# Raw x is transposed and the layernorm of the first attention moved into the weights and the evictions

### What does this kernel compute?

```python
def _layernorm(x, axis=-1, eps=1e-05):
    m = jnp.mean(x, axis=axis, keepdims=True)
    v = jnp.var(x, axis=axis, keepdims=True)
    return (x - m) / jnp.sqrt(v + eps)

def _L0_attn_ref(x, w_qkv, w_proj, b_proj):            # 8 heads of 32
    qkv = (x @ w_qkv.T).reshape(B, N, 3, C)
    q, k = relu(heads(q)), relu(heads(k))
    vk = einsum('bhen,bhdn->bhed', v_with_a_row_of_ones, k)
    out = einsum('bhed,bhdn->bhen', vk, q)
    out = out[:, :, :-1] / (out[:, :, -1:] + EPS)
    return out @ w_proj.T + b_proj

x = x + _L0_attn_ref(_layernorm(x), ...)
x = x + _L0_ffn_ref(_layernorm(x), ...)     # two experts, a gate picks one
x = x + _L1_attn_ref(_layernorm(x), ...)    # 16 heads of 128
x = x + _L1_ffn_ref(_layernorm(x), ...)     # ternary weights, gelu
```

### Which lines change?

Raw x is transposed, without waiting for its normalization. The mean is taken out of wk and wq instead: a product of each with I - 1/C (item `wc`, float32, left in a PSUM bank, from which high and low parts are made). The factor 1/std is applied by ScalarE where K and q leave PSUM, one tile at a time because the scale is a column; K is written twice, as the high part and in place in PSUM. x comes in one transfer of 1 MB behind wk rather than in four. The identity is made on the chip. X now has x's rows as the stationary operand, so it gives what the four xk transposes gave, and those are gone. The column sums are 16 matmuls of ones against K's parts rather than a column copied out and turned by two transposes. Five of the heat items (3, 7, 8, 9, 11) are no longer in the order. All four orders differ.

```diff
 PE_ORDER = """
-heat.0 heat.4 heat.11 T.0.0 heat.3 T.0.1 K.0 q.0 T.0.2 K.1 X.0 T.0.3 K.2 X.1 K.3 q.1 X.2 X.3 ks q.2 xk q.3 vk OT.0 M
-OT.1 heat.9 pr.0 pr.1 heat.8 OT.2 heat.7 pr.2 T.1.0 T.1.1 OT.3 H.0.0 pr.3 H.0.1 H.0.2 T.1.2 H.0.3 H.1.0 H.1.1 H.1.2
...
-Y.3.1 G.0 G.1 RW.0 RW.1 G.2 G.3 RW.2 kb.0 kb.1 kb.2 s.0 s.1 heat.10 RW.3 t.0 t.1 U.0 U.1 o.0 o.1 heat.1 T.3.0 heat.5
-T.3.1 heat.2 h3.0 h3.1 h3.2 h3.3 y3.0 y3.1 y3.2 y3.3
+heat.0 wc.wk T.0.0 T.0.1 heat.4 K.0 wc.wq T.0.2 T.0.3 K.1 q.0 ks.0 K.2 q.1 ks.1 K.3 q.2 ks.2 X.0 ks.3 X.1 X.2 X.3 q.3
+vk OT.0 OT.1 M OT.2 pr.0 pr.1 pr.2 OT.3 T.1.0 T.1.1 pr.3 H.0.0 H.0.1 H.0.2 T.1.2 H.0.3 H.1.0 H.1.1 H.1.2 T.1.3 H.1.3
...
+G.1 RW.0 G.2 G.3 RW.1 kb.0 kb.1 RW.2 kb.2 s.0 s.1 heat.10 RW.3 t.0 t.1 U.0 U.1 o.0 o.1 heat.1 heat.5 T.3.0 T.3.1
+heat.2 h3.0 h3.1 h3.2 h3.3 y3.0 y3.1 y3.2 y3.3
 ACT_ORDER (its end)
-N.2.1 W.wo1 H.3.3 R.2.1 vt.1 N.2.2 R.2.2 N.2.3 R.2.3 W.wo2 evG sx s.0 s.1 t.0 evR t.1 U.0 U.1 pre.gelu N.3.0 T.3.0
-N.3.1 T.3.1 h3.0 h3.1 h3.2 h3.3
+R.2.1 vt.0 H.3.3 W.wo2 N.2.2 vt.1 R.2.2 N.2.3 R.2.3 evG sx s.0 s.1 t.0 t.1 evR U.0 U.1 N.3.0 T.3.0 N.3.1 T.3.1 h3.0
+pre.gelu h3.1 h3.2 h3.3

-            load_x(0)
             load("wk", wk)
-            sp.dma_start(cols[:], columns).then_inc(cols_in, 16)
-            for p in range(1, PAIRS):
-                load_x(p)
+            sp.dma_start(x[:], x_in).then_inc(x_in_s, 16)
             load("wq", wq)
+            sp.dma_start(cols[:], columns[:, P:]).then_inc(cols_in, 16)
...
-            nc.scalar.activation(ones[:], onesf[:], ACT.Copy).then_inc(ones_set, 1)      # ScalarE
+            nc.vector.tensor_copy(ones[:], onesf[:]).then_inc(ones_set, 1)               # VectorE
...
                 elif kind == "K":                                                        # ScalarE
+                    act.wait_ge(rstd_ready, norm(0, p) + 1)
                     act.wait_ge(k_filled, p + 1)
-                    nc.scalar.activation(Kh[:, ts, :], ps[:, p % 2, :].rearrange("p (t c) -> p t c", t=2),
-                                         ACT.Relu).then_inc(k_hi, 1)
+                    for i in range(2):
+                        tile_rstd, bank = rstd[:, norm(0, p) % 4, i:i + 1], ps[:, p % 2, i * C:(i + 1) * C]
+                        nc.scalar.activation(Kh[:, 2 * p + i, :], bank, ACT.Relu, scale=tile_rstd)
+                        last = nc.scalar.activation(bank, bank, ACT.Relu, scale=tile_rstd)
+                    last.then_inc(k_hi, 1)
...
-                    if kind == "T":                                                      # TensorE
+                    if kind == "T" and at[0] == 0:
+                        pe.wait_ge(x_in_s, 16)
+                        src = x[:, 2 * at[1]:2 * at[1] + 2, :]
+                    elif kind == "T":
                         pe.wait_ge(xn_ready, norm(*at) + 1)
...
+                elif kind == "wc":
+                    k, = at
+                    pe.wait_ge(centre_set, 2)
+                    pe.wait_ge(w_in[k], 16)
+                    for i in range(CH):
+                        last = product(centred_bank(k)[:, i, :],
+                                       [(centre[:, 0 if c == i else 1, :], raw[k][:, c, :]) for c in range(CH)])
+                    last.then_inc(centred[k], 1)
+                elif kind == "ks":
+                    p, = at
+                    pe.wait_ge(w_lo["wk"], 1)
+                    pe.wait_ge(k_hi, p + 1)
+                    for part in (Kh, Kl):
+                        if part is Kl:
+                            pe.wait_ge(k_lo, p + 1)
+                        for t in (2 * p, 2 * p + 1):
+                            last = mm(ps[:, 5, 0:C], ones[:], part[:, t, :], start=(part is Kh and t == 0),
+                                      stop=(part is Kl and t == TB - 1))
+                    last.then_inc(krow_filled, 1)
```

More of the change, by code:

```diff
@@ L71 @@
+vk OT.0 OT.1 M OT.2 pr.0 pr.1 pr.2 OT.3 T.1.0 T.1.1 pr.3 H.0.0 H.0.1 H.0.2 T.1.2 H.0.3 H.1.0 H.1.1 H.1.2 T.1.3 H.1.3
+Y.0.0 Y.0.1 H.2.0 H.2.1 H.2.2 Y.1.0 Y.1.1 fs H.2.3 H.3.0 ws H.3.1 H.3.2 vt.0 Y.2.0 H.3.3 Y.2.1 Y.3.0 Y.3.1 G.0 vt.1
+G.1 RW.0 G.2 G.3 RW.1 kb.0 kb.1 RW.2 kb.2 s.0 s.1 heat.10 RW.3 t.0 t.1 U.0 U.1 o.0 o.1 heat.1 heat.5 T.3.0 T.3.1
+heat.2 h3.0 h3.1 h3.2 h3.3 y3.0 y3.1 y3.2 y3.3
 """
 ACT_ORDER = """
-W.wk T.0.0 W.wq pre.gelu T.0.1 K.0 R.0.0 R.0.1 T.0.2 K.1 T.0.3 R.0.3 W.w0a K.2 W.w1a R.0.2 q.0 K.3 W.w1b kx q.1 xk q.2
@@ L74 @@
-q.3 fa.0 OT.0 M W.w0b OT.1 OT.2 N.1.0 N.1.1 T.1.0 T.1.1 OT.3 H.0.0 N.1.2 H.0.1 H.0.2 H.0.3 N.1.3 fa.1 T.1.2 H.1.0
-H.1.1 H.1.2 fa.2 T.1.3 W.wo3 H.1.3 fa.3 H.2.0 H.2.1 W.wo0 H.2.2 W.k H.2.3 pre.exp ws H.3.0 H.3.1 vt.0 H.3.2 R.2.0
-N.2.1 W.wo1 H.3.3 R.2.1 vt.1 N.2.2 R.2.2 N.2.3 R.2.3 W.wo2 evG sx s.0 s.1 t.0 evR t.1 U.0 U.1 pre.gelu N.3.0 T.3.0
-N.3.1 T.3.1 h3.0 h3.1 h3.2 h3.3
+pre.gelu T.0.0 W.wk T.0.1 K.0 W.wq R.0.0 T.0.2 T.0.3 K.1 q.0 K.2 R.0.1 q.1 K.3 R.0.2 q.2 R.0.3 W.w0a xk q.3 OT.0 OT.1
+M W.w1a W.w1b OT.2 W.w0b fa.0 N.1.0 OT.3 N.1.1 T.1.0 T.1.1 H.0.0 N.1.2 H.0.1 T.1.2 H.0.2 fa.1 H.0.3 N.1.3 H.1.0 H.1.1
@@ L82 @@
[L82 to L85, removed]
+S.0.0 T.0.0 lW.wk S.0.1 N.0.0 S.0.2 T.0.1 lW.wq K.0 T.0.2 S.0.3 N.0.1 N.0.2 T.0.3 K.1 K.2 lR.0.0 N.0.3 K.3 lD.0 nd.0
@@ new lines @@
+lD.1 lN.0 nd.1 xk lD.2 nd.2 vk lD.3 M nd.3 pr.0 S.1.0 pr.1 S.1.1 pr.2 T.1.0 T.1.1 S.1.2 pr.3 lW.w0b.0 S.1.3 lW.w1a.1
+lH.0.0 lH.0.1 mk.0 lH.0.2 mk.1 lH.0.3 lH.1.0 mk.2 T.1.2 mb.0 Y.0.0 lH.1.1 T.1.3 mb.1 lH.1.2 lH.1.3 lH.2.0 mb.2 Y.0.1
+Y.1.0 S.2.0 lH.2.1 lH.2.2 N.2.0 lH.2.3 Y.1.1 fs S.2.1 ft.0 mk.3 lH.3.0 lH.3.1 Y.2.0 lH.3.2 lW.wo3 lH.3.3 mb.3 Y.2.1
+Y.3.0 S.2.2 Y.3.1 S.2.3 lR.2.2 lR.2.3 ft.1 evG kb.0 ft.2 lsx ft.3 kb.1 kb.2 s.0 s.1 p.0 ft.4 p.1 evR pb.0 pb.1 wb.0
+ft.5 wb.1 o.0 S.3.0 o.1 S.3.1 T.3.0 T.3.1 ft.6 ft.7 h3.0 lg.0 h3.1 lg.1 h3.2 lg.2 h3.3 lg.3 y3.3
@@ L91 @@
+lW.k.0 lR.2.0 S.2.2 B.2.0 S.2.3 lW.wo1 lW.wo2 S.3.0 S.3.1 B.3.0
 """
@@ L100 @@
 PE_PLAN, ACT_PLAN, DVE_PLAN, POOL_PLAN = (stages(o) for o in (PE_ORDER, ACT_ORDER, DVE_ORDER, POOL_ORDER))
-TURNS = ("T", "OT", "xk")
+TURNS = ("T", "OT")
 SPLIT_TURNS = ("T",)
@@ L147, in transformer @@
         xTh, xTl = place("xTh", [P, CH, T], F32R, top), place("xTl", [P, CH, T], F32R, top)
-        NCOL = 2 * P + 2 * FT + F1T + QH
+        NCOL = P + 2 * FT + F1T + QH
         cols = place("cols", [P, NCOL], F32, top)
+        identity = place("identity", [P, P], F32, top)
         NROW = 7 * C + QH * D1
@@ L176, in transformer @@
         at_, parts = 0, {}
-        for n, w in (("ident", P), ("block", P), ("b0a", FT), ("b1a", FT), ("fb1", F1T), ("bq", QH)):
+        for n, w in (("block", P), ("b0a", FT), ("b1a", FT), ("fb1", F1T), ("bq", QH)):
             parts[n] = cols[:, at_:at_ + w]
             at_ += w
-        ident = parts["ident"]
+        ident = identity[:]
         row = {n: rowc[:, i * C:(i + 1) * C] for i, n in enumerate(("bproj", "b0b", "b1b", "bo", "fb2", "g0", "g1"))}
@@ L209, in transformer @@
             raw[k] = place(f"{k}_raw", [P, CH, C], F32, lin)
[L210 to L211 removed]
+        Kh, Kl = place("Kh", [P, TB, C], F32R, lin), place("Kl", [P, TB, C], F32R, lin)
         XK = place("XK", [P, CH, C], F32, lin)
[L213 removed]
+        centre = place("centre", [P, 2, P], F32, lin)
         Q = place("Q", [P, TB, C], F32, lin)
@@ L234, in transformer @@
         ps = ctx.enter_context(nc.psum_tensor("ps", [P, 8, 512], F32))
-        x_in_s = [sem(f"x_loaded{p}") for p in range(PAIRS)]
+        x_in_s, ident_set = sem("x_loaded"), sem("identity_set")
         cols_in, rows_in = sem("columns_loaded"), sem("rows_loaded")
@@ L254, in transformer @@
         q_filled, q_act = sem("q_filled"), sem("q_activated")
-        kcol_ready, krow_filled = sem("kcol_ready"), sem("krow_filled")
+        krow_filled = sem("krow_filled")
         qk_ready = [sem(f"qk_ready{p}") for p in range(PAIRS)]
         den_ready, m_filled, m_ready = sem("den_ready"), sem("m_filled"), sem("m_ready")
-        kx_filled, kx_copied = sem("kx_filled"), sem("kx_copied")
+        kx_filled, xk_ready = sem("kx_filled"), sem("xk_ready")
+        centre_set = sem("centre_set")
+        centred = {k: sem(f"centred_{k}") for k in ("wk", "wq")}
         vk_filled, bd_done = sem("vk_filled"), sem("bd_done")
@@ L329, in slot, with centred_bank @@
             return norm(k, p) % XSLOTS
+        def centred_bank(k):
+            return ps[:, {"wk": 5, "wq": 4}[k], :].rearrange("p (c n) -> p c n", c=CH)
         def pair(p):
@@ L346, in low_weight @@
                 eng.wait_ge(w_hi[k], 1)
-                m = [raw[k][:], f32(wh[k][:]), wl[k][:]]
+                m = [centred_bank(k) if k in centred else raw[k][:], f32(wh[k][:]), wl[k][:]]
                 if half:
@@ L378, in normal_rows @@
                 k2, p2 = NORMS[n - XSLOTS]
-                if k2 != 2:
+                if k2 in (1, 3):
                     eng.wait_ge(xT_filled, turn(("T", k2, p2)) + 1)
@@ L409, in products @@
         def products(eng, p):
-            eng.wait_ge(krow_filled, 1)
```

(113 more changed lines are left out.)

24 lines of the change are left out of this document (6 added, 18 removed).

### What did one profiled run look like?

One profiled execution on the slowest core, in us unless ns is written; L12 is line 12 of the kernel. 1 busy time (PEld: TensorE's weight loads), 2 busy tenths in 40 slices (PEclk: granted clock), 3 DMA queues, 4 the chain that ended last, 5 costly groups with the idle time before them and its releaser, 6 DMA issues.

```text
span 149.4 us, 2474 instructions; the slowest of 8 cores (146.2 to 149.4 us)
## 1 busy us (share of the span) xinstructions
PE 136.7 (91%) x832; PEld 119.8 (80%) x832; DVE 95.4 (64%) x243; ACT 75.1 (50%) x135; POOL 69.1 (46%) x87
## 2 busy tenths in 40 slices
PE   3994999999999799999899999999997999985992
PEld 3782999989887588899599799999785887864892
DVE  1238793339773969379938987667215398974682
ACT  4106457826608478997860999200472004734440
POOL 1105268860799595601995430899924000037100
PEclk9999599999999999999999999999999999999999
DMA  3899699810000019990000000000000000000002
GB/s 62 147 196 383 212 334 302 352 53 0 2 4 0 0 44 316 317 362 22 0 4 0 0 2 0 4 0 0 0 0 4 0 0 0 0 0 0 2 4 70
DMA packets 3324, 11.96 MB, mean 80 GB/s; under 512 B 368, under 2 KB 752, under 8 KB 2800
## 3 DMA queue, kind: packets, MB, share of 16 engines
q1 hardware_dynamic: 3312, 11.81, 25.3%
HBM read 11.54 MB, written 0.26 MB: 79 GB/s over the span
## 4 chain that ended last, share of the span: by engine, by line
PE 75%; DVE 8%; DMA 6%; issue 4%; POOL 2%; ACT 1%; SPq 1%; DVEq 0%; ACTq 0%; POOLq 0%
PE ps L910 51%; PE ps L1094 8%; DMA x<-in_x 6%; PE ps L1078 4%; PE ps L976 4%; PE ps L949 3%; PE ps L1183 2%; PE ps L928 2%; DVE stats L690 1%; DVE x L756 1%; POOL rstd L502 1%; ACT xn L390 1%; DVE den L744 1%; DVE qk L415 1%; POOL shift L499 1%
## 5 line engine op out<-in xcount | busy, mean ns | idle before, releaser
L496 POOL TENSOR_SCALAR vare<-mv 128x2 f32<-128x2 f32 (+1 forms) x14 | 4.5, 323 | 37.8 <-DVE mv L695 37.4
L928 PE MATMUL ps<-ones 128*128 128x512 f32 x56 | 18.1, 468 | 2.4 <-ACT ones L528 2.4
L390 ACT ACTIVATE xn<-x,shift,rstd 128x256 f32<-128x256 f32 x16 | 8.9, 600 | 16.8 <-POOL shift L508 16.8
L928 PEld LDWEIGHTS ps<-ones 128*128 128x128 f32 x56 | 12.0, 226 | 4.8 <-ACT ones L528 2.4
L596 ACT ACTIVATE hh<-ps,cols 128x512 fp32r<-128x512 f32 x16 | 11.1, 697 | 9.0 <-PE ps L910 8.6
L522 POOL TENSOR_TENSOR x<-x,rowc 128x512 f32<-128x512 f32 x10 | 12.8, 1289 | 4.3 <-ACT xn L390 3.4
L690 DVE BATCH_NORM_STATS2 stats<-x 128x6 f32<-128x256 f32 x26 | 9.8, 416 | 6.4 <-DMA x<-in_x 6.2
L367 DVE TENSOR_TENSOR hl<-ps,hh 128x512 fp32r<-128x512 f32 x16 | 10.5, 684 | 3.8 <-ACT ps L597 2.4
L789 DVE SCALAR_TENSOR_TENSOR x<-ps,mask,x 128x256 f32<-128x256 f32 x16 | 7.0, 478 | 6.6 <-PE ps L910 6.6
L597 ACT ACTIVATE ps<-ps,cols 128x512 f32<-128x512 f32 x16 | 10.7, 669 | 0.0
L704 DVE TENSOR_TENSOR xTl<-ps,xTh 128x512 fp32r<-128x512 f32 (+1 forms) x10 | 6.3, 634 | 5.9 <-ACT xTh L558 5.9
(11 more groups left out here) (200 smaller groups left out, 448.9 us busy)
## 6 DMA issues: line engine op xcount, KB each, us to landing
wo_raw<-in_wo SPq DMA_DIRECT2D x1, 2048.0 KB, 9.7
rowc<-in_rows SPq DMA_DIRECT2D x1, 1152.0 KB, 12.1
x<-in_x SPq DMA_DIRECT2D x4, 256.0 KB, 9.3
f1raw<-in_f SPq DMA_DIRECT2D x1, 1024.0 KB, 18.2
f2raw<-in_f SPq DMA_DIRECT2D x1, 1024.0 KB, 21.2
w0a_raw<-in_w0a SPq DMA_DIRECT2D x1, 512.0 KB, 13.4
w0b_raw<-in_w0b SPq DMA_DIRECT2D x1, 512.0 KB, 13.9
w1a_raw<-in_w1a SPq DMA_DIRECT2D x1, 512.0 KB, 14.5
```

Source lines behind the costliest of these rows:

```text
L390: last = eng.activation(xn[:, slot(k, p), i, :], x[:, t, :], ACT.Identity, bias=shift[:, n % 4, i:i + 1], scale=rstd[:, n % 4, i:i + 1])
L928: mm(ps[:, 1 if at[0] in (6, 7, 8) else 0, :], ones[:], ones[:].rearrange("p (a n) -> p a n", a=1).to_broadcast([P, 4, P]), start=True, st ...
```

### How fast was the old version?

| | |
|---|---|
| time, median of 3 runs | 151.65 us (151.42 to 152.52) |
| span of the profiled execution | 149.4 us on its slowest core (cores 146.2 to 149.4) |
| TensorE (PE) busy | 136.7 us, 91% |
| VectorE (DVE) busy | 95.4 us, 64% |
| ScalarE (ACT) busy | 75.1 us, 50% |
| GpSimd (POOL) busy | 69.1 us, 46% |
| mean granted TensorE clock, 15 to 20 us | 0.66 of full speed, 1.00 in the other 5 us stretches up to 60 us |
| chain that ended last | PE 75%, DVE 8%, DMA 6%, issue 4% |

### What did the forecast say?

TensorE was taken to bound most of the kernel, behind a start that waits for x. The terms -1.0 -0.9 -0.9 -1.0 +1.0 +0.8 sum to -2.0, so 149.6 us, range 147.4 to 152.0.

### Did it help?

The kernel now needs 3.7% less time.

The kernel after takes 145.94 us in the median against 151.85 us for the kernel before, run beside it. The ratio is 0.963, with a 95% interval of 0.958 to 0.969. Of the four executions of the kernel after one took 156.58 us, with two cores at 0.87 of the full clock; such a slower state strikes single executions of several kernels here, the kernel before among them, and the ratios and intervals leave it out.

The account below looks back on a forecast made before the run.

Parts of the forecast that it names:

- the sum: Whole kernel: the forecast's gains and losses added up, -2.0 us, giving 149.6 us.
- the idle time ahead of RW.2: Second attention: 1.0 us of idle time, awaiting a low part of wo from GpSimd, would be filled with other products.
- the gelu table: Last stage: the table, now loaded at h3.0, takes 1.28 us, of which about 1.0 would show at the end.
- K would start at 12.3 us: Start: the single transfer of x lands near 10 us, so K starts 2.7 us earlier.
- BD: From K's start to the masking of vk: about 22.2 us of work plus some 1.5, so BD near 36, 1 us earlier.
- half of the lowered clock at the start: K.0 and q.0: 1.7 us gained if x comes early enough to avoid the low clock; half counted, 0.9.
- waits on ScalarE: From K to BD: some 1.5 us more for the clock or for ScalarE, whose K eviction grows to four instructions.
- The centring product: Between K's start and BD: four new centring matmuls, near 1.1 us.
- the column sums: Between K's start and BD: sixteen matmuls, 1.9 us.
- The heat matmuls (matmuls of ones that only keep TensorE busy) ahead of the projection: Ahead of the projection: this heat goes, gaining another 0.9 us.
- Dropping the heat between projection and the expert layer: Between the projection and H: the clock may drop, costing up to 1.7 us; half counted, 0.8.

Follow-up runs that it names:

- the new front and the old late orders: Kernel after with the kernel before's order behind the first projection product, and three heat items put back before the second layernorm's transposes: 153.30 us, ratio 1.009.

### Why the gain was more than twice the one predicted

**The main cause** is the new order of the work behind the first projection product, which the sum counted as nothing: 1.0 us gained in the idle time ahead of RW.2 (a product of the rows with wo in the second attention), 1.0 us lost to the gelu table. With that order alone, and the old products, the kernel takes 148.37 us against 151.78 (ratio 0.980, 0.969 to 0.990), which is 3.1 us of about 5.6 (0.963 of 151.85 us). The interval allows 1.6 to 4.7, so whether it is more than half is not settled. The other 2.5 us appear when the new handling of x and the dropped heat items are added to that order. They would be about 3.4 without the lowered clock that dropping the heat let in: with two heat items put back the kernel takes 144.62 us (0.957). Added to the old order the new handling of x makes the kernel slower (153.30 us, ratio 1.009, with the heat matmuls in place; 153.64 us without).

**Step by step, on the slowest core of each kernel (span 149.4 to 144.1 us).** The marks are the first product with wk (K), the fold with the projection (M), the first projection product (pr.0), the transpose of the second layernorm's third pair (T.1.2), the start of the second attention (G.0), its first scores (s.0), and the last product.

- *K would start at 12.3 us instead of 15.05, and BD (the masking of vk, right ahead of M) 1 us earlier, 1.9 if half of the lowered clock at the start is counted.* M starts 1.9 us earlier (37.48 to 35.56 us), so the total was right, but by luck. K starts at 11.45. From K to M the work grew: on cores at the full clock from 21.0 to 24.2 us, 3.2 us. The sum had 22.2 us of work there, and 1.5 for the clock or for waits on ScalarE. The centring product on the way takes 1.73 us by the chain of the kernel after and not 1.1 (eight matmuls in the trace where the program has four), the column sums take 2.3 us and not 1.9, and four groups of transposes stand there, not two. ScalarE kept TensorE waiting nowhere on this way. The lowered clock at the start, counted with half a chance, was gone on every core; it had cost 1.5 us on the slowest.
- *The heat matmuls (matmuls of ones that only keep TensorE busy) ahead of the projection would give back 0.9.* M to pr.0 went from 2.34 to 1.61 us: 0.7.
- *Dropping the heat between projection and the expert layer would cost 0.8, half of 1.7.* It cost the slowest core 1.7 us, as the clock fell on three of eight cores: with two heat items put back, the stretch from pr.0 to T.1.2 fell from 16.55 to 14.89 us. Since the slowest core sets the time, half a chance per core should have been counted as nearly the full price.
- *The idle 1.0 us ahead of RW.2 would be filled.* It was, and G.0 to s.0 fell by 1.4 us (20.1 to 18.7). But this part of the order would not have done it alone: in the run that had only the order from G.0 on, G waited 2.7 us for VectorE's low parts, and the kernel gained nothing (ratio 1.004).
- *The gelu table load would show with 1.0 us at the end.* It shows with nothing. This is the first step that failed. The load ran while ScalarE had nothing else to do, ahead of the wait for the first h3 product (the last layer's first), and ScalarE still idled 0.47 us behind it. By the Trainium skill, "ScalarE: Activation LUTs", section "What ACT_TABLE_LOAD costs", a load is about 1283 ns and a drain of some 1380 ns comes with a switch. The load of 1.28 us agrees. The drain does not show: the 1.75 us from the load's start to the gelu leave no room for it, and in the kernel before the instruction behind the last load begins 0.02 us after the load's end.
- *Not in the sum at all: what the other moved items bring.* This is the second failed step, and the larger one: 2.9 us on the slowest core (2.8 on one at the full clock) were never looked for, because the sum was made from the start of the kernel and from one idle stretch. From pr.0 to T.1.2 it is 1.5 us on cores at the full clock (16.4 to 14.9). The denominators of the last pair are worked out ahead of the first projection result instead of behind the second one's statistics, so the transpose of the last pair's q fills TensorE's idle time ahead of the second layernorm's first transpose, and the last projection product fills the one behind its second. But the order alone gives 0.2 of these 1.5 us. In the run that had it with the old heat, TensorE worked without a pause from pr.0 to the last q transpose, 1.85 us of it heat. So the other 1.3 us most likely come from dropping that heat, which the prediction counted as a cost alone; a run with the order changed and the heat dropped, and nothing else, was not made. From T.1.2 to G.0 it is 0.6 us (0.5 at the full clock), and 0.8 us behind the scores.

Put together on the slowest core: -1.9 -0.7 +1.7 (lowered clock) -1.4 (G.0 to s.0) -1.5 (pr.0 to T.1.2 without the clock) -0.6 -0.8 = -5.2 of the 5.3 us by which its span fell.

**Where the last 0.8 us came from.** The old order has two engines collide there, and the new one does not. The last stage of the kernel before, VectorE and GpSimd while the second tile is normalized:

```profile
134.34 0.49 DVE L885 TENSOR_SCALAR scratch<-f2raw,nthr 128x512 f32<-128x512 f32 x1
134.49 0.42 POOL L496 TENSOR_SCALAR vare<-mv 128x1 f32<-128x1 f32 x1 [0.38 <-DVE mv L695]
134.86 0.75 DVE L887 SCALAR_TENSOR_TENSOR f2t<-f2raw,thr,scratch 128x512 fp32r<-128x512 f32 x1
134.99 0.70 POOL L499 TENSOR_SCALAR shift<-mv 128x2 f32<-128x2 f32 x1
135.66 0.57 POOL L502 TENSOR_TENSOR rstd<-vare,mhalf 128x1 f32<-128x1 f32 x1
```

and of the kernel after, where that piece of VectorE's work (ft.6, the two rows of DVE) stands behind both transposes:

```profile
129.79 0.23 POOL L502 TENSOR_SCALAR vare<-mv 128x1 f32<-128x1 f32 x1 [0.34 <-DVE mv L706]
130.11 0.23 POOL L505 TENSOR_SCALAR shift<-mv 128x2 f32<-128x2 f32 x1
130.29 0.57 POOL L508 TENSOR_TENSOR rstd<-vare,mhalf 128x1 f32<-128x1 f32 x1
```

The same two small instructions of GpSimd take 0.42 and 0.70 us beside VectorE's work, and 0.23 each without it. The two transposes of the last layernorm are 1.68 us apart instead of 2.38, which is 0.7 of the 0.8 us. They are 1.68 us apart in the run with only the order from G.0 on, too, and it has the same 0.8 us.

**Why the front counts for the slowest core and hardly for the others.** Before, x came in four transfers, and K.0 began between 13.3 and 15.0 us on the eight cores; after, with one transfer of 1 MB, between 10.4 and 11.9. So in the mean of the eight cores K.0 begins 3.0 us earlier, and the 3.2 us of added work take that back. What is left is the clock. Before, three cores, the slowest among them, lost 1.5 us to a lowered clock between K.0 and M, and M began between 34.3 and 37.5 us; after, no core did, and M began between 34.6 and 36.1. T.1.2 began between 53.1 and 56.2 us before; after, with the heat put back, between 51.3 and 52.2. On a core at the full clock that got x early, both kernels reach pr.0 at the same time (36.65 and 36.59 us). The runs do not part the single transfer from the raw transposes; that was not tried and stays open.

### What carries over to other kernels?

- When a change replaces the whole order of the work, look for every idle stretch and every slowed instruction of the old order, to the end of the kernel, and ask of each whether the new order removes it. The stage in which the products changed held 2.7 of 5.3 us on the slowest core, and next to nothing on a core that had received x early.
- Do not take a part of an order for granted without the rest. The tail of a good order, taken alone, gained nothing (ratio 1.004), the new front with the old order behind it lost 0.9%, and heat matmuls that had cost nothing stood in the way (1.85 us of TensorE's work) once other work was moved there.
- A time that is that of the slowest of eight cores is helped by what narrows their spread. Price a loss that strikes three of eight cores as if it struck the slowest. Before giving up filling matmuls, try a few of them in the idle time that is left: eight, in stretches of 1.1 and 0.9 us, kept the clock up here.

### What did the runs show of the hardware that was not expected?

- A load of ScalarE's table runs ahead of the wait that the function behind it has: it began at 132.95 us, in idle time, although the first gelu could not begin before 134.70. Another load of the same kernel began 10 us ahead of its function:

```profile
109.07 1.28 ACT L642 ACT_TABLE_LOAD   x1
119.04 0.40 ACT L642 ACTIVATE S<-S,smax 128x128 f32<-128x128 f32 x1 [8.69 <-DVE smax L842]
```

  The kernel before loads the gelu table by hand (rows below), and its last stage, from the first h3 product to the last product, takes the same 7.94 us as that of the kernel after.

```profile
130.33 1.28 ACT L605 ACT_TABLE_LOAD   x1
131.63 0.20 ACT L605 ACTIVATE smax<-onesf 128x1 f32<-128x1 f32 x1
```

- VectorE's masked bias and GpSimd's adds of 128x1024, both reading SBUF, do not run side by side; one stands still. The masked bias of two tiles, in the kernel after, once begun while GpSimd was idle and once among its adds of 128x1024:

```profile
63.62 0.87 DVE L787 SCALAR_TENSOR_TENSOR x<-rowc,mask,x 128x256 f32<-128x256 f32 x2
...
66.61 3.02 DVE L787 SCALAR_TENSOR_TENSOR x<-rowc,mask,x 128x256 f32<-128x256 f32 x2
...
64.12 2.63 POOL L408 TENSOR_TENSOR scratch<-wo_raw 128x1024 f32<-128x1024 f32 x1 [2.06 <-ACT scratch L656]
66.83 5.05 POOL L411 TENSOR_TENSOR scratch<-scratch,wo_raw 128x1024 f32<-128x1024 f32 x2
```

  The pair that began half a microsecond ahead of GpSimd's add took 0.87 us; the one that fell among them took 3.02, and 5.19 in the run with the new front and the old late orders. The Trainium skill, "SBUF — State Buffer", section "SBUF: two separate sides", says that VectorE with two SBUF inputs and a reading GpSimd instruction take a pair of ports as an exclusive lock for a whole instruction. The rows agree: the pair of 3.02 us is 2.15 us longer, about one of GpSimd's adds of 2.4 to 2.6 us, and the pair of 5.19 us is 4.3 longer, about two.
- Idle stretches of 1.1 and 0.9 us on TensorE ahead of the two transposes were followed by a lowered clock (a mean of 0.66 between 45 and 50 us) on three of eight cores and not on the other five, in the same program. It differs from execution to execution which cores it strikes. In the kernel before one core idled 3.17 us ahead of T.0.1 and kept the full clock in the next 5 us, while another idled 2.17 us and fell to 0.66.
